# Attention and MoE layer on one core: output projection centred ahead of time, two norms' variances from ScalarE's sums of squares, one key/value tile moved back to VectorE

## The chip, the core and the metric

The kernel runs on one core of a Trainium2 chip. The metric is the device time of one execution in microseconds (us), as the median of several. The engines are called as in the profile: PE (TensorE, with PEld for its weight loads), DVE (VectorE), ACT (ScalarE), POOL (GpSimd), and SP (SyncE, which issues most DMAs).

## The reference

Two batches of 512 tokens with 256 features go through two sandwich sublayers, each with a norm before it and another before its sum is added:

```python
x = x + _layernorm(attention(_layernorm(x)))
x = x + _layernorm(moe(_layernorm(x)))

# attention: 16 heads of 16, Q = relu(proj)*decay, K = relu(proj)*decay, V = proj
KV = einsum('bhnd,bhne->bhde', K, V);  Ksum = K.sum(axis=2)
Z = 1.0 / (einsum('bhnd,bhd->bhn', Q, Ksum)[..., None] + EPS)
out = einsum('bhnd,bhde->bhne', Q, KV) * Z
return einsum('bnm,dm->bnd', out, Wo) + bo

# moe: 32 experts of 96, top 8 of a softmax, glu = silu(g) * u, weighted sum of the down products
def _layernorm(x, eps=1e-05):
    m = mean(x); v = var(x)
    return (x - m) / sqrt(v + eps)
```

## The kernel before

All engines run programs written out by hand in one block; each engine takes its instructions in the order of the text, and semaphores join them. Tokens lie in 4 tiles of 128 partitions for each batch. Products are made with fp32 operands that are split into a high and a low part (three products for one), so PE does most of the time. After attention come 24 chunks of the experts for batch 0 and 24 for batch 1, a long, regular stretch in which PE is almost always at work. Before it stands the attention stage of both batches, which is interleaved: while batch 0 goes through its output projection, its norm, its sum and the norm ahead of the experts, PE makes batch 1's keys, values and queries.

What matters here is this interleaved stretch. Its steps, by engine:

- PE: `turn_rows(0)`, `projection(0)` (eight products of qT with the output weights `w_att[:, k, QKV:]`), `keys_values(1, ...)` of tiles 1 and 2, queries of part 0, tile 3, queries of part 1, then `states(1)`. `states` waits until all of batch 1's key/value tiles are out of PSUM, because its sums go to two of their banks. Then the turning of batch 0's expert input, numerators, routing, and the experts.
- DVE: adds the bias while it takes a result out of PSUM (`projection` L1044 for att, `keys_values` L997 for kv), takes each norm's statistics (`take_stats` L947, then `variance` L953 and L956, which gives vareps), centres the front two tiles (L976), and makes the sum x1 = att * rstd + x (`residual`, L981, in place in x_sb).
- ACT: centres the back two tiles (L735), applies relu and decay to the keys (`keys`, L757), copies the turned rows (L729), splits weights for the experts (L763).
- POOL: `inverse_root` (L339) raises vareps to the power -1/2. Key/value tile 2 of batch 1 (KV_POOL) goes another way than the others: ACT copies it raw out of PSUM (L859) and POOL adds the bias (L372).

The order on DVE around the change is given by these lines at its end; a step further down runs only when those before it are done:

```python
keys_values(1, range(1))
norm_projection(0, project=True)
center_projection(0)
keys_values(1, range(1, 2))
residual(0, range(TILES))
stats_x1(0, range(TILES))
variance(LN_X1[0])
keys_values(1, range(3, TILES))
expert_input(0)
states(1)
```

After the routing of batch 0, the combined weights go to DRAM and are spread back by twelve DMAs (L310) over the partitions of `turned`; the first products of the experts wait for them.

Of the kernel before, what the change touches and what calls it, by code (L numbers as in the profile page):

```python
# [12 lines left out]
P = 128  # L13
# [27 lines left out]
KV_POOL = 2  # L41
# [6 lines left out]
def attention_moe_kernel(nc, x, w_qkvo, bias_q, bias_rows, gate_w, ffn_w, c_cols, c_mats, c_sel, out):  # L48
# [5 lines left out]
    with ExitStack() as ctx:  # L54
# [3 lines left out]
        def sem(name):  # L58
            return ctx.enter_context(nc.semaphore(name))
# [28 lines left out]
        shift = sb("shift", [P, NORMS, TILES])  # L88
        neg_half = sb("neg_half", [P, TILES])
# [96 lines left out]
        wo_in = sem("wo_in")  # L186
        mats_in = sem("mats_in")
# [32 lines left out]
        kv_biased_pool = sem("kv_biased_pool")  # L220
        kv_raw = sem("kv_raw")
# [109 lines left out]
        def _(pool):  # L331
# [19 lines left out]
            def step(j, s, gu=None, dn=None):  # L351
# [3 lines left out]
                if dn is not None:  # L355
# [15 lines left out]
            pool.wait_ge(kv_raw, 1)  # L371
            nc.gpsimd.tensor_tensor(kv[:, 1, KV_POOL, :, 0:P], kv[:, 1, KV_POOL, :, 0:P],  # L372
                                    bias_sb[:, 0:2 * D_MODEL].rearrange("p (m e) -> p m e", e=P),
                                    ALU.add).then_inc(kv_biased_pool, 1)
# [26 lines left out]
        def _(pe):  # L401
# [87 lines left out]
            def states(b):  # L489

                pe.wait_ge(kv_biased, TILES + (TILES - 1) * b)
                if b == 1:
                    pe.wait_ge(kv_raw, 1)
                for t in range(TILES):
                    pe.wait_ge(k_ready, TILES * b + t + 1)
                    for m in range(KD):
                        mm = product(state_bank(b, m)[:, 0:P + 1], kv[:, b, t, m, 0:P],
                                     kv[:, b, t, KD + m, :], t == 0, t == TILES - 1)
                mm.then_inc(state_psum, 1)
# [12 lines left out]
            def projection(b, tiles=range(TILES)):  # L512

                pe.wait_ge(wo_in, 16)
                for t in tiles:
                    pe.wait_ge(oT_ready, KD * b + t // 2 + 1 if WIDE[b] else KD * (b + 1))
                    c = t * D_MODEL % 512 if ATT_BANKS[b].count(ATT_BANKS[b][t]) > 1 else 0
                    for k in range(KD):
                        mm = product(bank(ATT_BANKS[b][t])[:, c:c + D_MODEL],
                                     qT[:, b, k, t * P:(t + 1) * P], w_att[:, k, QKV:], k == 0, k == KD - 1)  # L520
                    if last_in_bank(ATT_BANKS, b, t):
                        mm.then_inc(att_psum, 1)
# [202 lines left out]
        def _(act):  # L725
# [17 lines left out]

            def queries(b, parts=range(KD)):
                for m in parts:
                    act.wait_ge(q_psum, KD * b + m + 1)
                    nc.scalar.activation(qT[:, b, m, :], q_bank(b, m), ACT.Relu,
                                         bias=bq_sb[:, m:m + 1]).then_inc(q_ready, 1)

            def keys(b, tiles=range(TILES)):  # L750

                for t in tiles:
                    if b == 1 and t == KV_POOL:
                        act.wait_ge(kv_biased_pool, 1)
                    else:
                        act.wait_ge(kv_biased, TILES * b + t + 1 - (b == 1 and t > KV_POOL))
                    nc.scalar.activation(kv[:, b, t, 0:KD, 0:P], kv[:, b, t, 0:KD, 0:P], ACT.Relu,  # L757
                                         scale=cols[:, 0, t:t + 1]).then_inc(k_ready, 1)
# [62 lines left out]
            def center_last():  # L821

                for n, pair in zip(LN_LAST, (FRONT, BACK)):
                    act.wait_ge(shift_ready, n + 1)
                    for t in pair:
# [26 lines left out]
            split_gu(0, 0, 0)  # L852
            out_turned(qT, 0, 0, oT_psum, oT_ready, WIDE[0])
            keys(1, range(1))
            split_gu(1, 1, 1)
            center(LN_ATT[0], att[:, 0], rows(att, 0), att_back)
            keys(1, range(1, 2))
            act.wait_ge(kv_psum, TILES + KV_POOL + 1)
            nc.scalar.copy(kv[:, 1, KV_POOL, :, 0:P],  # L859
                           kv_bank(1, KV_POOL).rearrange("p (m e) -> p m e", e=P)).then_inc(kv_raw, 1)  # L860
# [70 lines left out]
        def _(dve):  # L931
# [106 lines left out]

            def projection(b, tiles):

                for t in tiles:
# [4 lines left out]

            def norm_projection(b, project=False):

                def ready(t):
                    if project and t + 1 < TILES:  # L1050
                        projection(b, range(t + 1, t + 2))
                    dve.wait_ge(att_biased, TILES * b + t + 1)

                if project:
                    projection(b, range(1))
                ln_stats(LN_ATT[b], rows(att, b), ready)
# [4 lines left out]
            def residual(b, tiles):  # L1061

                for t in tiles:
                    wait_centered(att_front, att_back, b, t)
                    add_normed(LN_ATT[b], t, x1[:, b, t, :], att[:, b, t, :], x_sb[:, b, t, :]).then_inc(x1_ready, 1)
# [4 lines left out]
            def expert_input(b):  # L1070
                dve.wait_ge(oT_psum, KD * (b + 1))
                ln_apply(LN_X1[b], y_sb[:, b], rows(x1, b), z_front)
# [142 lines left out]
            states(0)  # L1215
            dve.wait_ge(cols_in, 16)
# [3 lines left out]
            norm_projection(0, project=True)  # L1220
            center_projection(0)
            keys_values(1, range(1, 2))
            residual(0, range(TILES))
            stats_x1(0, range(TILES))
            variance(LN_X1[0])
# [107 lines left out]
```

## Time and profile before

| what | value |
|---|---|
| median of 3 runs | 262.97 us (262.85 to 263.42) |
| the profiled execution's own time | 263.61 us |
| its span in the profile | 261.7 us |
| mean granted TensorE clock | 0.995 |
| PE busy | 248.2 us (95%) |
| DVE busy | 170.7 us (65%) |
| ACT busy | 127.8 us (49%) |
| POOL busy | 127.6 us (49%) |

All times of rows are counted from the start of the span. Where a row merges several instructions (x4), its first number is the start of the first, its second the time that they cover together.

### The profile page before, as it was taken

The page shows a single profiled execution, that of the slowest core. Times are in us where ns is not written, and L with a number is a line of the kernel's source. Part 1 is how long each engine was busy: PE and PEld are TensorE (multiplying, and loading weights), DVE is VectorE, ACT ScalarE, POOL GpSimd, SP SyncE. Part 2 cuts the span into 40 slices and gives each one's busy share as a digit, 9 for nine tenths or more (in the row PEclk, how much of TensorE's full clock was granted, in tenths as well). Part 3 has the DMA queues.
Part 4 walks back from the last instruction along what each step waited for, and adds up shares of the span by engine and source line. Part 5 has one row for each costly group of instructions (what it writes and reads, how often), then busy time and mean ns, then how long its engine had stood idle before and what let it go on. Part 6 is the DMA issues. An engine that isn't in the chain of part 4 may idle for free.

```text
span 261.7 us, 3776 instructions
## 1 busy us (share of the span) xinstructions
PE 248.2 (95%) x1160; PEld 201.6 (77%) x1160; DVE 170.7 (65%) x355; ACT 127.8 (49%) x252; POOL 127.6 (49%) x115
## 2 busy tenths in 40 slices
PE   7999989996999899999999999999999999999991
PEld 1687868884787688788888888888888888888881
DVE  3776877384689856386666657876665665656646
ACT  3563343723463656466356364635535445455432
POOL 1421331131765575534665765566575565655712
PEclk9999999999999999999999999999999999999997
DMA  7999900075000000000000830110000000000002
GB/s 215 352 432 423 416 15 3 10 193 127 1 0 4 0 0 3 0 0 0 0 0 28 222 85 3 40 43 0 0 0 0 0 0 0 0 0 0 0 3 80
DMA packets 7453, 17.64 MB, mean 67 GB/s; under 512 B 1232, under 2 KB 4432, under 8 KB 6672
## 3 DMA queue, kind: packets, MB, share of 16 engines
q1 hardware_dynamic: 7168, 17.22, 19.7%
q10 hardware_dynamic: 272, 0.26, 0.3%
q8 instruction: 7, 0.11, 0.2%
q14 instruction: 6, 0.05, 0.1%
HBM read 16.29 MB, written 1.18 MB: 67 GB/s over the span
## 4 chain that ended last, share of the span: by engine, by line
PE 72%; DVE 12%; DMA 5%; issue 3%; ACT 3%; POOL 2%; SPq 1%; DVEq 0%; POOLq 0%; ACTq 0%
PE psum L414 43%; PE psum L403 26%; DMA turned<-comb_rows 3%; DVE glu L1116 2%; DVE stats L947 2%; DVE x_sb L981 2%; PE psum L429 2%; DVE glu L1120 1%; DMA x_sb<-in_x 1%; POOL rstd L339 1%; SPq L310 1%; DVE kv L997 1%; PE psum L609 1%; DMA comb_rows<-combT 1%; DVE mv L953 1%
## 5 line engine op out<-in xcount | busy, mean ns | idle before, releaser
L344 POOL TENSOR_TENSOR guL<-w_raw,guH 128x512 fp32r<-128x512 f32 x48 | 62.2, 1295 | 90.6 <-ACT guH L763 90.6
L414 PE MATMUL psum<-zH,guH 128*128 128x512 f32 x192 | 75.9, 396 | 1.4 <-POOL guL L344 1.4
L414 PE MATMUL psum<-zH,guL 128*128 128x512 f32 x192 | 74.8, 390 | 0.0
L800 ACT CAST split<-glu 128x512 fp32r<-128x512 f32 x48 | 29.8, 620 | 87.5 <-DVE glu L1120 76.0
L403 PE MATMUL psum<-split 128*128 128x512 f32 x270 | 68.7, 390 | 2.5 <-ACT split L800 2.5
L403 PEld LDWEIGHTS psum<-split 128*128 128x128 f32 x270 | 50.4, 188 | 13.6 <-issue 3.2
L348 POOL TENSOR_TENSOR split<-w_raw,split 128x256 fp32r<-128x256 f32 x47 | 52.6, 1118 | 15.7 <-ACT split L768 15.7
L414 PE MATMUL psum<-zL,guH 128*128 128x512 f32 x192 | 59.2, 389 | 0.0
L1110 DVE TENSOR_TENSOR split<-glu,split 128x512 fp32r<-128x512 f32 x48 | 33.2, 692 | 27.8 <-ACT split L800 27.6
L414 PEld LDWEIGHTS psum<-zH,guH 128*128 128x128 f32 x192 | 36.0, 188 | 9.9 <-issue 1.9
L414 PEld LDWEIGHTS psum<-zL,guH 128*128 128x128 f32 x192 | 36.0, 188 | 7.7
L414 PEld LDWEIGHTS psum<-zH,guL 128*128 128x128 f32 x192 | 36.1, 188 | 7.1
L1116 DVE TENSOR_TENSOR glu<-glu,kv 128x512 f32<-128x512 f32 x24 | 24.2, 1008 | 18.5 <-ACT glu L794 18.5
L1120 DVE TENSOR_TENSOR glu<-psum,glu 128x512 f32<-128x512 f32 x46 | 31.8, 692 | 4.8
L1116 DVE TENSOR_TENSOR glu<-glu,turned 128x512 f32<-128x512 f32 x22 | 20.9, 949 | 17.6 <-ACT glu L794 15.1
L794 ACT ACTIVATE glu<-psum 128x512 f32<-128x512 f32 x48 | 28.4, 594 | 5.7 <-PE psum L414 4.6
L763 ACT CAST guH<-w_raw 128x512 fp32r<-128x512 f32 (+1 forms) x48 | 29.6, 616 | 0.0
L768 ACT CAST split<-w_raw 128x256 fp32r<-128x256 f32 (+1 forms) x47 | 18.9, 402 | 1.1 <-PE psum L403 1.1
L339 POOL TENSOR_TENSOR rstd<-vareps,neg_half 128x4 f32<-128x4 f32 (+1 forms) x10 | 9.6, 958 | 18.8 <-DVE vareps L956 18.8
L403 PE MATMUL psum<-split,zH 128*128 128x512 f32 x32 | 9.0, 406 | 0.3 <-ACT zH L729 0.3
L947 DVE BATCH_NORM_STATS2 stats<-x_sb 128x6 f32<-128x256 f32 x16 | 5.9, 412 | 3.1 <-DMA x_sb<-in_x 3.1
L403 PE MATMUL psum<-zeros 128*128 128x512 bf16 x14 | 5.7, 560 | 1.9 <-DVE zeros L1173 1.2
(106 smaller groups left out, 195.7 us busy)
## 6 DMA issues: line engine op xcount, KB each, us to landing
w_raw<-in_ffn_w SPq DMA_DIRECT2D x6, 1536.0 KB, 16.4
w_att<-in_w_qkvo SPq DMA_DIRECT2D x4, 256.0 KB, 4.6
turned<-comb_rows SPq DMA_DIRECT2D x8, 128.0 KB, 4.7
turned<-comb_rows SPq DMA_DIRECT2D x4, 256.0 KB, 5.7
kv<-comb_rows SPq DMA_DIRECT2D x8, 128.0 KB, 4.4
kv<-comb_rows SPq DMA_DIRECT2D x4, 256.0 KB, 5.2
out<-att SPq DMA_DIRECT2D x8, 128.0 KB, 1.8
x_sb<-in_x SPq DMA_DIRECT2D x3, 256.0 KB, 4.7
```

The lines of the kernel that those rows point to most:

```text
L339: nc.gpsimd.tensor_tensor(rstd[:, n, tiles], vareps[:, n, tiles], neg_half[:, tiles], ALU.pow).then_inc(ln_rstd, 1)
L344: nc.gpsimd.tensor_tensor(guL[:, j, :], w_raw[:, c, 0:GU], guH[:, j, :], ALU.subtract).then_inc(guL_ready, 1)
L348: nc.gpsimd.tensor_tensor(dnL[:, j, :], w_raw[:, c, GU:W_CHUNK], dnH[:, j, :], ALU.subtract).then_inc(dnL_ready, 1)
L403: return nc.tensor.matmul(dst, lhs, rhs, start=start, stop=stop)
L414: mm = nc.tensor.matmul(dst, a, right[second], start=start and n == 0, stop=stop and n == last)
L763: nc.scalar.copy(guH[:, j, :], w_raw[:, c, 0:GU]).then_inc(guH_ready, 1)
L768: nc.scalar.copy(dnH[:, j, :], w_raw[:, c, GU:W_CHUNK]).then_inc(dnH_ready, 1)
L794: nc.scalar.activation(glu[:, j, :], bank(BANK_G + j), ACT.Silu).then_inc(silu_ready, 1)
L800: nc.scalar.copy(gluH[:, j, :], glu[:, j, :]).then_inc(gluH_ready, 1)
L1110: nc.vector.tensor_tensor(gluL[:, j, :], glu[:, j, :], gluH[:, j, :], ALU.subtract).then_inc(gluL_ready, 1)
L1116: nc.vector.tensor_tensor(glu[:, j, :], glu[:, j, :], weight_tiles[b][:, g, :], ALU.mult).then_inc(first_product, 1)
L1120: nc.vector.tensor_tensor(glu[:, j, :], bank(BANK_U + j), glu[:, j, :], ALU.mult).then_inc(glu_ready, 1)
```

## The change

- ACT takes each row of the output weights and the output bias, sums it (an activation with `accum_out`, scaled by -1/256), and adds the negated mean to it in place. PE's `projection` and DVE's `projection` wait for this. With weights and bias centred, att has a mean of zero over its features, so no centring of att follows for batch 0.
- Batch 0's norm of att: ACT squares each tile with a sum of squares (`square_projection`); DVE adds eps (`mean_squares`). No bn_stats, bn_aggr, shift or centring.
- Batch 0's norm of x1: the mean of x1 is the mean of the input, which is known from the first norm (`input_means`); ACT squares x1 minus this mean with a sum (`square_x1`).
- Key/value tile 2 of batch 1 is taken out by DVE like the others; ACT's copy and POOL's addition are gone.
- Batch 1's norms are as before.

```diff
@@ POOL
             inverse_root(LN_ATT[0])
-            pool.wait_ge(kv_raw, 1)
-            nc.gpsimd.tensor_tensor(kv[:, 1, KV_POOL, :, 0:P], kv[:, 1, KV_POOL, :, 0:P],
-                                    bias_sb[:, 0:2 * D_MODEL].rearrange("p (m e) -> p m e", e=P),
-                                    ALU.add).then_inc(kv_biased_pool, 1)
             inverse_root(LN_X1[0])
@@ PE
-                pe.wait_ge(kv_biased, TILES + (TILES - 1) * b)
-                if b == 1:
-                    pe.wait_ge(kv_raw, 1)
+                pe.wait_ge(kv_biased, TILES * (b + 1))
...
-                pe.wait_ge(wo_in, 16)
+                pe.wait_ge(wo_centered, KD)
@@ ACT
+            def center_output_weights():
+                act.wait_ge(wo_in, 16)
+                act.wait_ge(bias_in, 16)
+                rows_out = [w_att[:, k, QKV:] for k in range(KD)] + [bias_sb[:, 2 * D_MODEL:]]
+                for n, row in enumerate(rows_out):
+                    nc.scalar.activation(squares[:, n, :], row, ACT.Copy, scale=-1.0 / D_MODEL,
+                                         accum_out=wo_mean[:, n:n + 1]).then_inc(wo_summed, 1)
+                for n, row in enumerate(rows_out):
+                    act.wait_ge(wo_summed, n + 1)
+                    nc.scalar.activation(row, row, ACT.Identity, bias=wo_mean[:, n:n + 1]
+                                         ).then_inc(wo_centered if n < KD else bo_centered, 1)
+            def square_projection():
+                for t in range(TILES):
+                    act.wait_ge(att_biased, t + 1)
+                    nc.scalar.activation(squares[:, t, :], att[:, 0, t, :], ACT.Square, scale=1.0 / 16,
+                                         accum_out=mean_sq[:, 0, t:t + 1]).then_inc(att_squared, 1)
+            def square_x1():
+                act.wait_ge(shift_ready, LN_ATT[0] + 1)
+                for t in range(TILES):
+                    act.wait_ge(att_squared, t + 1)
+                    act.wait_ge(x1_ready, t + 1)
+                    nc.scalar.activation(squares[:, t, :], x1[:, 0, t, :], ACT.Square, scale=1.0 / 16,
+                                         bias=shift[:, LN_ATT[0], t:t + 1],
+                                         accum_out=mean_sq[:, 1, t:t + 1]).then_inc(x1_squared, 1)
...
             split_gu(0, 0, 0)
+            center_output_weights()
             out_turned(qT, 0, 0, oT_psum, oT_ready, WIDE[0])
             keys(1, range(1))
             split_gu(1, 1, 1)
-            center(LN_ATT[0], att[:, 0], rows(att, 0), att_back)
+            square_projection()
             keys(1, range(1, 2))
-            act.wait_ge(kv_psum, TILES + KV_POOL + 1)
-            nc.scalar.copy(kv[:, 1, KV_POOL, :, 0:P],
-                           kv_bank(1, KV_POOL).rearrange("p (m e) -> p m e", e=P)).then_inc(kv_raw, 1)
+            square_x1()
             keys(1, BACK)
@@ DVE
+            def input_means():
+                for n, pair in ((0, FRONT), (1, BACK)):
+                    r = slice(pair[0], pair[1] + 1)
+                    m = nc.vector.tensor_scalar(shift[:, LN_ATT[0], r], mv[:, LN_IN[n], r, 0], -1.0 / 16, None, ALU.mult)
+                m.then_inc(shift_ready, 1)
+            def mean_squares(n, which, squared):
+                dve.wait_ge(squared, TILES)
+                nc.vector.tensor_scalar(vareps[:, n, :], mean_sq[:, which, :], LN_EPS, None, ALU.add).then_inc(ln_var, 1)
...
             states(0)
+            input_means()
...
             keys_values(1, range(1))
-            norm_projection(0, project=True)
-            center_projection(0)
+            projection(0, range(TILES))
+            mean_squares(LN_ATT[0], 0, att_squared)
             keys_values(1, range(1, 2))
             residual(0, range(TILES))
-            stats_x1(0, range(TILES))
-            variance(LN_X1[0])
+            keys_values(1, range(2, 3))
+            mean_squares(LN_X1[0], 1, x1_squared)
             keys_values(1, range(3, TILES))
             expert_input(0)
```

How this moves instructions is seen best on DVE, from the last statistics of the projection to the taking out of batch 1's key/value tile 3. The names: kv is a key/value tile, att the projection, x_sb the sum x1, stats and mv the statistics, vareps what POOL waits for. Before:

```order
L947 BN_STATS stats<-att 128x6 [waits att_biased] x2
L953 BN_AGGR mv<-stats 128x2 [waits dve_local] x4
L956 TENSOR_SCALAR vareps<-mv 128x4 [waits dve_local]
L974 TENSOR_SCALAR shift<-mv 128x4
L976 TENSOR_SCALAR att<-att,mv 128x256 x2
L997 TENSOR_TENSOR kv<-psum,bias_sb 128x4x128 [waits kv_psum]
L981 SCALAR_TENSOR_TENSOR x_sb<-att,rstd,x_sb 128x256 [waits ln_rstd,att_front] x2
L981 SCALAR_TENSOR_TENSOR x_sb<-att,rstd,x_sb 128x256 [waits ln_rstd,att_back] x2
L947 BN_STATS stats<-x_sb 128x6 [waits x1_ready] x4
L953 BN_AGGR mv<-stats 128x2 [waits dve_local] x4
L956 TENSOR_SCALAR vareps<-mv 128x4 [waits dve_local]
L997 TENSOR_TENSOR kv<-psum,bias_sb 128x4x128 [waits kv_psum]
```

Ten of these twelve rows serve the two norms and the sum; the second kv row, tile 3's, stands behind them all. And now DVE's same stretch, with the kv row of tile 0 and the four att rows ahead of it:

```order
L1022 TENSOR_TENSOR kv<-psum,bias_sb 128x4x128 [waits kv_psum]
L1082 TENSOR_TENSOR att<-psum,bias_sb 128x256 [waits att_psum,bo_centered]
L1082 TENSOR_TENSOR att<-psum,bias_sb 128x256 [waits att_psum] x3
L1074 TENSOR_SCALAR vareps<-mean_sq 128x4 [waits att_squared]
L1022 TENSOR_TENSOR kv<-psum,bias_sb 128x4x128 [waits kv_psum]
L1006 SCALAR_TENSOR_TENSOR x_sb<-att,rstd,x_sb 128x256 [waits ln_rstd] x4
L1022 TENSOR_TENSOR kv<-psum,bias_sb 128x4x128 [waits kv_psum]
L1074 TENSOR_SCALAR vareps<-mean_sq 128x4 [waits x1_squared]
L1022 TENSOR_TENSOR kv<-psum,bias_sb 128x4x128 [waits kv_psum]
```

The statistics are gone from DVE, one kv row more stands there (tile 2, behind x1), and the last kv row (tile 3) now stands behind a wait for ACT's sums of x1.

On ACT, from the first split of expert weights (guH) to the keys of tiles 2 and 3. turned is the turned attention output that the projection reads. Now:

```order
L789 CAST guH<-w_raw 128x512 [waits ffn_in0]
L749 ACTIVATE squares,wo_mean<-w_att 128x256 [waits bias_in,wo_in]
L749 ACTIVATE squares,wo_mean<-w_att 128x256
L749 ACTIVATE squares,wo_mean<-bias_sb 128x256
L753 ACTIVATE w_att<-w_att,wo_mean 128x256 [waits wo_summed] x2
L753 ACTIVATE bias_sb<-bias_sb,wo_mean 128x256 [waits wo_summed]
L728 COPY turned<-psum 128x2x256 [waits oT_psum] x2
L783 ACTIVATE kv<-kv,cols 128x2x128 [waits kv_biased]
L789 CAST guH<-w_raw 128x512
L760 ACTIVATE squares,mean_sq<-att 128x256 [waits att_biased] x4
L783 ACTIVATE kv<-kv,cols 128x2x128 [waits kv_biased]
L769 ACTIVATE squares,mean_sq<-x_sb,shift 128x256 [waits x1_ready,att_squared,shift_ready]
```

Six instructions stand in front of the copies to turned that were not there, eight squares stand where two centrings, one copy out of PSUM and their waits stood. On POOL the only row that is gone is the addition of the bias to kv; on PE no product moved, only the semaphores of two waits differ.

## Rows read from the trace of the kernel before

**Rows 1.** The page: busy time of the engines; the granted clock and the DMA engines' share in 40 slices (tenths).
```profile
PE 248.2 (95%) x1160; PEld 201.6 (77%) x1160; DVE 170.7 (65%) x355; ACT 127.8 (49%) x252; POOL 127.6 (49%) x115
PEclk9999999999999999999999999999999999999997
DMA  7999900075000000000000830110000000000002
```

**Rows 2.** The chain of waits in order of time (start us, us, what), 30.8 to 39.
```profile
30.76 1.12 POOL rstd L339
...
32.39 2.20 DVE x_sb L981 x3
34.59 1.31 DVE stats L947 x4
...
36.22 0.17 DVE vareps L956
...
37.04 2.05 PE psum L403 x16
```

**Rows 3.** Timeline of PE, 25 to 40: start, us, instruction, idle before it and its releaser.
```profile
25.38 3.69 PE L403 MATMUL psum<-w_att,turned 128*128 128x256 f32 x16
...
35.30 0.61 PE L414 MATMUL psum<-zL,split 128*128 128x512 f32 x2
37.04 2.05 PE L403 MATMUL psum<-kv 128*128 128x129 f32 x16 [1.12 <-DVE kv L997]
```

**Rows 4.** Timeline of DVE in the same stretch.
```profile
28.25 0.42 DVE L1044 TENSOR_TENSOR att<-psum,bias_sb 128x256 f32<-128x256 f32 x1
...
29.11 0.42 DVE L1044 TENSOR_TENSOR att<-psum,bias_sb 128x256 f32<-128x256 f32 x1
...
30.51 0.17 DVE L956 TENSOR_SCALAR vareps<-mv 128x4 f32<-128x4 f32 x1
...
31.99 2.60 DVE L981 SCALAR_TENSOR_TENSOR x_sb<-att,rstd,x_sb 128x256 f32<-128x256 f32 x4
...
36.30 0.68 DVE L997 TENSOR_TENSOR kv<-psum,bias_sb 128x512 f32<-128x512 f32 x1
```

**Rows 5.** Line L981 from 33.1 on alone, and where two stand undisturbed (ns, min/median/max).
```profile
L981 DVE SCALAR_TENSOR_TENSOR x_sb<-att,rstd,x_sb x1: 1409/1409/1409, 33.2 to 33.2; 128x256 f32<-128x256 f32 x1
L981 DVE SCALAR_TENSOR_TENSOR x_sb<-att,rstd,x_sb x2: 478/480/483, 32.0 to 32.4; 128x256 f32<-128x256 f32 x2
```

**Rows 6.** Timeline of POOL.
```profile
32.97 1.35 POOL L372 TENSOR_TENSOR kv<-kv,bias_sb 128x512 f32<-128x512 f32 x1 [1.09 <-ACT kv L859]
```

**Rows 7.** Timeline of ACT.
```profile
21.21 0.61 ACT L763 CAST guH<-w_raw 128x512 fp32r<-128x512 f32 x1
24.65 0.59 ACT L729 COPY turned<-psum 128x512 f32<-128x512 f32 x1 [2.84 <-PE psum L429]
...
30.79 0.91 ACT L735 ACTIVATE att<-att,shift 128x256 f32<-128x256 f32 x2 [3.76 <-DVE shift L974]
...
34.35 0.51 ACT L757 ACTIVATE kv<-kv,cols 128x256 f32<-128x256 f32 x1 [1.46 <-POOL kv L372]
```

**Rows 8.** Lines of ACT: one instruction each (ns, min/median/max, when, form).
```profile
L781 ACT ACTIVATE expd<-shifted x1: 418/418/418, 47.1 to 47.1; 128x256 f32<-128x256 f32 x1
L768 ACT CAST split<-w_raw x2: 404/410/417, 43.5 to 53.1; 128x256 fp32r<-128x256 f32 x2
L832 ACT ACTIVATE scratch<-neg_half x1: 205/205/205, 2.5 to 2.5; 128x4 f32<-128x4 f32 x1
```

**Rows 9.** Issue of the output weights' DMA (L299) and its time to landing.
```profile
L299 SPq DMA_DIRECT2D w_att<-in_w_qkvo x1: 551/551/551, 6.5 to 6.5; - x1
...
DMA to landing us min/median/max: 5.2/5.2/5.2
```

**Rows 10.** The chain of waits from batch 0's combined weights to the first experts.
```profile
50.30 1.63 DMA comb_rows<-combT
...
55.15 7.70 DMA turned<-comb_rows
```

More of the change, by code:

```diff
@@ L40 @@
 QKV = 3 * D_MODEL
-KV_POOL = 2
 FRONT, BACK = (0, 1), (2, 3)
@@ L88, in attention_moe_kernel @@
         shift = sb("shift", [P, NORMS, TILES])
+        squares = sb("squares", [P, TILES, D_MODEL])
+        mean_sq = sb("mean_sq", [P, 2, TILES])
+        wo_mean = sb("wo_mean", [P, KD + 1])
         neg_half = sb("neg_half", [P, TILES])
@@ L186, in attention_moe_kernel @@
         wo_in = sem("wo_in")
+        wo_summed = sem("wo_summed")
+        wo_centered = sem("wo_centered")
+        bo_centered = sem("bo_centered")
+        att_squared = sem("att_squared")
+        x1_squared = sem("x1_squared")
         mats_in = sem("mats_in")
@@ L219, in attention_moe_kernel @@
         kv_biased = sem("kv_biased")
-        kv_biased_pool = sem("kv_biased_pool")
-        kv_raw = sem("kv_raw")
         k_ready = sem("k_ready")
@@ L752, in keys @@
                 for t in tiles:
[L753 to L756, printed above, removed]
+                    act.wait_ge(kv_biased, TILES * b + t + 1)
                     nc.scalar.activation(kv[:, b, t, 0:KD, 0:P], kv[:, b, t, 0:KD, 0:P], ACT.Relu,
@@ L1037, in attention @@
                 attention_rows(b, (2, 3), inverses(b, (2, 3), second))
+            def input_means():
[6 more added lines that the diff above has]
+                nc.vector.tensor_scalar(vareps[:, n, :], mean_sq[:, which, :], LN_EPS, None, ALU.add).then_inc(ln_var, 1)
             def projection(b, tiles):
+                dve.wait_ge(bo_centered, 1)
                 for t in tiles:
@@ L1045, in projection @@
                                             bias_sb[:, 2 * D_MODEL:], ALU.add).then_inc(att_biased, 1)
[L1047 to L1056, printed above, removed]
             def center_projection(b):
@@ L1063, in residual @@
                 for t in tiles:
-                    wait_centered(att_front, att_back, b, t)
+                    if b == 1:
+                        wait_centered(att_front, att_back, 0, t)
                     add_normed(LN_ATT[b], t, x1[:, b, t, :], att[:, b, t, :], x_sb[:, b, t, :]).then_inc(x1_ready, 1)
@@ L1071, in expert_input @@
                 dve.wait_ge(oT_psum, KD * (b + 1))
-                ln_apply(LN_X1[b], y_sb[:, b], rows(x1, b), z_front)
+                if b == 1:
+                    ln_apply(LN_X1[b], y_sb[:, b], rows(x1, b), z_front)
+                    return
+                n = LN_X1[0]
+                dve.wait_ge(ln_rstd, n + 1)
+                nc.vector.scalar_tensor_tensor(shift[:, n, :], shift[:, LN_ATT[0], :], 16.0, rstd[:, n, :],
+                                               ALU.mult, ALU.mult).then_inc(shift_ready, 1)
+                for t in FRONT:
+                    nc.vector.tensor_scalar(y_sb[:, 0, t, :], x1[:, 0, t, :], mv[:, LN_IN[0], t, 0:1], rstd[:, n, t:t + 1],
+                                            ALU.subtract, ALU.mult).then_inc(z_front, 1)
             def choose(b):
```

## The prediction, made before the changed kernel ran

> **What bounds the kernel now.** I read the page first: PE is busy for 95% of the span and its granted clock is at the full level (2.4 GHz) in every slice but the last [rows 1]. So only what closes a gap of PE, or takes away work of PE, can shorten the time; the change takes no product away. The second view is the chain of waits, which tells where PE's start is set by others. Between 30.8 and 37.0 us it doesn't run over PE: it goes through POOL's root for the norm of att, DVE's sums x1, their statistics, vareps and the taking out of kv tile 3, and only then to PE's states [rows 2]. The third is PE's timeline: from 25.38 on it works without a gap to 35.30 + 0.61 = 35.91 (the end of the last queries), then it idles for 1.12 until 37.04, released by DVE's kv row [rows 3]. This one gap is all that the change can win, unless it makes the work ahead of 35.91 start earlier, and that starts with the projection at 25.38, which waits for the turned attention output and not for a norm. The reader is to keep two numbers: PE can begin its states at 35.91 at the earliest, and begins them at 37.04.
>
> That kv row, 36.30 to 36.98, starts late only because it stands on DVE behind the norm of x1 [rows 4]; its product was finished long before (queries of some 1.5 us lie between it and 35.91). And the x1 rows themselves are slow: undisturbed one takes 0.48, with starts 0.40 apart, but the fourth takes 1.41, from 33.18 on, while POOL adds the bias to tile 2 from 32.97 to 34.32 [rows 5, 6]. The four cover 2.60 where 3 x 0.40 + 0.48 = 1.68 would do [rows 4].
>
> The Trainium skill (SBUF — State Buffer, Who interferes with whom) says that a VectorE instruction with two SBUF inputs contends with a GpSimd instruction that reads SBUF; these rows agree. If the slow row had another cause and stayed, the four would end 0.92 later, and the sum below would lose some 0.05, since ACT is nearly as late.
>
> **The change, part by part.** Let r be what an activation's sum (`accum_out`) costs on ACT on top of the activation. No row of before has one. From below r is 0 (the sum rides along). From above I take 0.5, one whole 128x256 activation again (rows of 0.42 to 0.50, [rows 7, 8]). If it is read out by a small instruction of its own, the nearest row is the smallest of ACT, a 128x4 activation of 0.205 [rows 8]; I take **r = 0.20**, as it is the only thing of that size. A 256-column activation takes 0.42 without and 0.50 with a pointer bias, and the next starts 0.08 ahead of its end (two cover 0.91) [rows 7, 8].
>
> *Centring weights and bias.* Three sums and three additions on ACT, in the gap between 21.82 and 24.65 [rows 7]. The weights landed at 6.5 + 5.2 = 11.7 [rows 9]. Sums: 3 x (0.32 + 0.20) = 1.56, by the copy's 0.404 [rows 8]; additions: 3 x 0.42 = 1.26. From 21.74 they end at about 24.6, just when the turned output comes at 24.65. Cost: 0 to 0.1, and all beyond r = 0.20 delays the projection by 3 x the excess. The gap has no slack left.
>
> *The norm of att.* DVE's last addition starts at 29.11 and ends at 29.53, as before. ACT squares tiles as they come (one each 0.86, by DVE's starts at 28.25 and 29.11 [rows 4]), so only the last counts: 29.53 + 0.05 + 0.42 + 0.20 = 30.20, vareps at 30.25 instead of 30.51 [rows 4]. Statistics, shift and centring (L947, L953, L974, L976) go away; on DVE they are covered by POOL's root, on the path they save these 0.26. From vareps to the first x1 it was 31.99 - 30.51 = 1.48 [rows 4], most of it the root of 1.12 [rows 2]. So x1 starts at 31.73. Tile 1's kv (0.68) fits below the root, as the centring did.
>
> *x1.* Without POOL's addition, four rows end at 31.73 + 1.68 = 33.41. Tile 2's kv, 0.68, follows on DVE beside ACT's squares and costs nothing; if ACT were done sooner it would be what is late next.
>
> *The norm of x1.* ACT gets the first x1 at 32.21 and then needs 0.42 + 0.20 = 0.62 for each, slower than DVE's 0.40: ACT ends at 32.26 + 4 x 0.62 + 0.08 = 34.82. DVE: vareps at 34.87, kv tile 3 0.08 later [rows 2, 4], 34.95 to 35.63. PE could begin its states at 35.68, but its queries end at 35.91, so PE itself is the bound, with 0.2 to spare. The keys of tiles 2 and 3 (L757) are then queued behind the squares, at 34.9 and 35.7; PE reaches tile 2 a microsecond after it begins. POOL's second root ends near 36.1, and DVE's and ACT's expert inputs are ready by 38.0, when PE's states end (37.04 + 2.05 - 1.1) [rows 3].
>
> *The means of the input*: two tiny DVE rows (vareps with 0.17 is the nearest, [rows 4]) after the states of batch 0, while DVE waits for numerators; nothing.
>
> *POOL's and ACT's rows for tile 2* (1.35 for POOL's [rows 6]) leave engines that had idle time there; their worth is the x1 row above.
>
> **Sum:** states start at 35.91 + 0.05 instead of 37.04: -1.08; centring, late by 0.0 to 0.2: +0.1. Net -0.98. Behind that nothing is tied to the absolute time: PE's next products, the routing and the spreading of weights (1.63 and 7.70 in the chain [rows 10]) move as one piece. The profiled execution has 263.61, so 262.6 by it; it lies 0.64 above the median of 262.97, and so the median becomes 262.97 - 0.98 = **262.0**.
>
> **The rivals.** (1) *ACT's sums become the bound*, r between 0.24 and 0.36. For r = 0.20 + e the start of the states is 35.6 + 8e (4e for four squares of x1, e for the last one of att, 3e for the centring). Past e = 0.04 this is later than 35.91. At r = 0.28 PE starts at 36.24, a gain of 0.8; at r = 0.32 at 36.56, a gain of 0.5. That gives 262.2 to 262.6. For it: the thin slack at 24.65 and at 35.91; against: only small terms are open.
>
> The Trainium skill (ScalarE: Activation LUTs, Rules for kernel authors) would leave additions and multiplications to VectorE rather than ScalarE. That is this rival seen from the rule: four statistics rows take 1.31 on DVE's part of the chain [rows 2], and four squares would take 2.48 on ACT.
>
> (2) *Slower: the sums cost a whole pass more.* By the same formula the gain is gone at 37.04, e = 0.18, r = 0.38. At r = 0.5 the states start at about 38.0: the projection waits 0.8 for its turned rows and its weights, and each x1 square takes 0.92. That is 1.0 slower, 263.9. For it: no row shows such a sum; against: the smallest instruction there costs 0.205.
>
> (3) *The gain is taken back.* The 7.70 of the spreading DMAs [rows 10] could land at another time than the order of issue says, and PE could wait longer there. Against: the load of expert weights is over by then (the DMA engines are idle from 33 us on, [rows 1]), and the DMAs wait for the combined weights alone. That gives about 262.9. The same time comes out if the gap before the states is held by something else than DVE's kv row, such as the keys of tile 3, which ACT makes in 0.51 after it [rows 7]; but PE started before that row ended.
>
> **How the numbers follow.** Forecast (0.75 to 1.15 gained): 0.60. Rival 1: 0.20, of which two thirds are over the bound. Rival 3 or no effect: 0.10. Rival 2: 0.10. The range goes from 261.7 (the full gap, nothing lost, and 0.15 for the scatter of the medians) to 262.9 (rival 3), leaving out rival 2 and a gain beyond the gap. About 0.2% (0.53 us) is what a measurement of this kernel can tell from no change. Faster by more than that: 0.60 + 0.13 + some of rival 3's spread = 0.77; within: 0.14; slower: 0.09.
>
> **What would show it.** PE's idle time before the states falls from 1.12 to below 0.1, and they begin near 36.0. The four x1 rows cover about 1.7, none over 0.5. ACT's sums have a start-to-start time near 0.6 (0.5 in the centring), and the copy of the turned output starts within 0.1 of 24.65. vareps of x1 starts near 34.9 instead of 36.22. The forecast is wrong if ACT's squares end after 35.1, if the projection starts after 25.6, or if PE's later idle times grow by what was won.

## The result and the profile after

| | before | changed |
|---|---|---|
| median of 11 runs | 262.97 us (262.18 to 263.60) | 261.83 us (260.55 to 262.56) |
| the profiled execution's own time | 263.61 us | 262.04 us |
| its span | 261.7 us | 260.1 us |
| DVE, ACT, POOL busy | 170.7, 127.8, 127.6 us | 163.0, 133.9, 126.2 us |

The ratio is 0.9951 with a 95% interval from 0.9932 to 0.9970, so the kernel became faster by 0.8 to 1.8 us. The same kernel, measured again later (e9 below), gave 0.9940 (0.9918 to 0.9963). Forecast was 0.98 us. The median of 261.83 lies inside the forecast's range, but the ratio applied to 262.97 gives 261.68, just below its lower end of 261.7. By which side of the end it fell is luck, since the interval is half a microsecond wide to either side. That more was won than the closed gap isn't luck: the traces show it, and what follows looks for that rest.

The timeline of PE in the changed kernel, from the projection on (start, us, instruction, idle before it and its releaser), answers to [rows 3]:

```profile
25.38 3.69 PE L404 MATMUL psum<-w_att,turned 128*128 128x256 f32 x16
...
35.28 0.62 PE L415 MATMUL psum<-zL,split 128*128 128x512 f32 x2
35.74 1.95 PE L404 MATMUL psum<-kv 128*128 128x129 f32 x16
```

The projection starts to the hundredth where it did, and the states follow the queries without a gap. The idle time of 1.12 is gone.

The timeline of DVE, which answers to [rows 4]; the line numbers are those of the changed kernel:

```profile
30.11 0.17 DVE L1074 TENSOR_SCALAR vareps<-mean_sq 128x4 f32<-128x4 f32 x1 [0.57 <-ACT squares L760]
30.49 0.69 DVE L1022 TENSOR_TENSOR kv<-psum,bias_sb 128x512 f32<-128x512 f32 x1 [0.21 <-PE psum L404]
31.41 1.67 DVE L1006 SCALAR_TENSOR_TENSOR x_sb<-att,rstd,x_sb 128x256 f32<-128x256 f32 x4 [0.22 <-POOL rstd L344]
33.00 0.68 DVE L1022 TENSOR_TENSOR kv<-psum,bias_sb 128x512 f32<-128x512 f32 x1
34.12 0.17 DVE L1074 TENSOR_SCALAR vareps<-mean_sq 128x4 f32<-128x4 f32 x1 [0.44 <-ACT squares L769]
34.58 0.69 DVE L1022 TENSOR_TENSOR kv<-psum,bias_sb 128x512 f32<-128x512 f32 x1 [0.28 <-PE psum L404]
```

The four x1 rows cover 1.67 instead of 2.60. In the last row DVE, which had been late for tile 3 by 1.75 (before, the product ended at 34.55 and the row began at 36.30), now waits for it: the bracket names PE as releaser. The direction of this wait has turned round, and that is the plainest sign that PE is the bound up to here.

The row of vareps for x1 stands at 34.12 instead of 36.22, 2.10 earlier. Three things add up to this: the x1 rows start 0.58 earlier (31.41 for 31.99), they take 0.93 less, and from their end to vareps it is 1.04 instead of 1.63, since ACT squares each tile as soon as it is there. Of these 2.10 PE could use only its idle time of 1.12.

The timeline of ACT shows what `accum_out` is: an instruction of its own behind each activation. Two of the centring's sums, its last additions, and two squares of x1:

```profile
21.72 0.42 ACT L749 ACTIVATE squares<-w_att 128x256 f32<-128x256 f32 x1
22.03 0.19 ACT L749 ACTIVATION_READ_ACCUMULATOR squares<-w_att 128x1 f32 x1
22.13 0.41 ACT L749 ACTIVATE squares<-w_att 128x256 f32<-128x256 f32 x1
...
23.73 0.50 ACT L753 ACTIVATE bias_sb<-bias_sb,wo_mean 128x256 f32<-128x256 f32 x1
24.65 0.59 ACT L728 COPY turned<-psum 128x512 f32<-128x512 f32 x1 [0.42 <-PE psum L430]
...
32.01 0.51 ACT L769 ACTIVATE squares<-x_sb,shift 128x256 f32<-128x256 f32 x1 [0.28 <-DVE x_sb L1006]
32.43 0.18 ACT L769 ACTIVATION_READ_ACCUMULATOR squares<-x_sb,shift 128x1 f32 x1
32.52 0.50 ACT L769 ACTIVATE squares<-x_sb,shift 128x256 f32<-128x256 f32 x1
```

The read-out takes 0.19 as a row, but it starts ahead of the end of its activation, and the next starts ahead of its end. What counts is the distance of starts: 0.41 for a sum without a pointer bias (0.32 would be an activation alone, by the prediction's estimate from [rows 8]), 0.51 for a square of x1 (0.42 alone, a row of 0.50 less the overlap of 0.08). So r, the price of a sum, is 0.09, not 0.20. The centring was done at 24.23, and ACT still idled for 0.42 before the turned output came.

Last, the chain of waits around the states and the weights, which answers to [rows 2, 10]:

```profile
35.91 1.79 PE psum L404 x16
37.70 0.87 PE psum L430 x8
...
48.31 0.58 ACT combT L814
...
48.92 1.64 DMA comb_rows<-combT
...
53.77 7.40 DMA turned<-comb_rows
```

The states begin 37.04 - 35.91 = 1.13 earlier. The row of the combined weights (combT) began at 49.70 before and begins at 48.31 now: 1.39 earlier. The missing 0.26 is in the states themselves: their part of the chain is 1.79 long, and was 2.05.

### The profile page after: what moved, and what is told of

The parts are those of the page before. It is cut to its first block, busy times and chain, and to the rows that moved or that the text cites. A ratio compares the mean times of both kernels' runs of the same rounds, so it can differ in the third digit from the quotient of the medians.

```text
span 260.1 us, 3784 instructions
## 1 busy us (share of the span) xinstructions
PE 249.0 (96%) x1160; PEld 203.0 (78%) x1160; DVE 163.0 (63%) x339; ACT 133.9 (51%) x274; POOL 126.2 (49%) x114
## 4 chain that ended last, share of the span: by engine, by line
PE 78%; DVE 8%; DMA 5%; issue 3%; ACT 2%; POOL 2%; SPq 1%; POOLq 0%; DVEq 0%; ACTq 0%
PE psum L415 46%; PE psum L404 28%; DMA turned<-comb_rows 3%; PE psum L430 2%; DVE stats L972 1%; DMA x_sb<-in_x 1%; DVE x_sb L1006 1%; DVE glu L1153 1%; SPq L315 1%; POOL guL L349 1%; DVE glu L1157 1%; POOL rstd L344 1%; PE psum L608 1%; DVE kv L1022 1%; DMA comb_rows<-combT 1%
## 5 line engine op out<-in xcount | busy, mean ns | idle before, releaser
L1153 DVE TENSOR_TENSOR glu<-glu,kv 128x512 f32<-128x512 f32 x24 | 21.1, 881 | 21.3 <-ACT glu L820 21.3
L1153 DVE TENSOR_TENSOR glu<-glu,turned 128x512 f32<-128x512 f32 x22 | 20.2, 917 | 18.1 <-ACT glu L820 15.9
L404 PE MATMUL psum<-w_att,turned 128*128 128x256 f32 x32 | 7.3, 381 | 0.0
```

The lines of the kernel that those rows point to most:

```text
L404: return nc.tensor.matmul(dst, lhs, rhs, start=start, stop=stop)
L1153: nc.vector.tensor_tensor(glu[:, j, :], glu[:, j, :], weight_tiles[b][:, g, :], ALU.mult).then_inc(first_product, 1)
```

## The experiments

The theory is called "one gap": the time follows the moment at which PE can begin its states, which can't lie ahead of the end of its queries, and all behind it moves as a piece. One addition was made to it after the result, and only the forecast of e4 states it: the states themselves take 0.26 longer behind an idle PE. Its rivals say that each piece of work taken away has a share. All runs are compared with the kernel before on the same chip; its median was 262.98 beside e1 to e8, and 263.15 beside e9. Each run was executed 6 to 12 times.

| run | median, us | ratio to before, 95% interval |
|---|---|---|
| e1 tile 2 alone | 262.80 | 0.9999 (0.9981 to 1.0017) |
| e2 all but tile 2 | 261.83 | 0.9950 (0.9932 to 0.9968) |
| e3 x1's sums and tile 2 | 261.60 | 0.9940 (0.9917 to 0.9963) |
| e4 x1's squares twice | 263.49 | 1.0013 (0.9994 to 1.0033) |
| e5 filled wait | 261.50 | 0.9949 (0.9932 to 0.9966) |
| e6 batch 1 not centred | 261.74 | 0.9965 (0.9947 to 0.9982) |
| e7 batch 1 by sums too | 260.55 | 0.9907 (0.9882 to 0.9932) |
| e8 e7 with the filled wait | 260.55 | 0.9909 (0.9887 to 0.9930) |
| e9 the changed kernel again | 261.63 | 0.9940 (0.9918 to 0.9963) |

**e1: the kernel before, with key/value tile 2 on DVE and nothing else.**

```diff
             residual(0, range(TILES))
+            keys_values(1, range(2, 3))
             stats_x1(0, range(TILES))
```

and without ACT's copy (L859), POOL's addition (L372) and their waits.

> Theory 'one gap': the time follows the start of PE's states of batch 1, which follows DVE's taking out of tile 3, and never lies ahead of PE's own queries (35.9). Here only the key/value tile moves to DVE; statistics stay. x1's four rows fall from 2.60 to about 1.7, tile 2 adds 0.6 and the statistics stay at 1.7, so tile 3 is taken out from about 35.95 and the states start near 36.7: PE's idle time 0.75 instead of 1.12, 0.4 faster than before. Rival 'less work on DVE': this part adds a row to DVE, so it gives nothing or 0.2 slower.

The trace has it as "one gap" said. Timeline of DVE, then of PE:

```profile
31.97 1.67 DVE L966 SCALAR_TENSOR_TENSOR x_sb<-att,rstd,x_sb 128x256 f32<-128x256 f32 x4
33.56 0.69 DVE L982 TENSOR_TENSOR kv<-psum,bias_sb 128x512 f32<-128x512 f32 x1
...
35.95 0.68 DVE L982 TENSOR_TENSOR kv<-psum,bias_sb 128x512 f32<-128x512 f32 x1
```

```profile
36.69 2.05 PE L396 MATMUL psum<-kv 128*128 128x129 f32 x16 [0.81 <-DVE kv L982]
```

With POOL's addition gone no x1 row is slow: the 0.93 that the fourth one took too long in [rows 5] came from it. But DVE takes tile 2 itself for 0.6, so PE starts only 0.35 earlier. The time came out at 0.9999 of before, and can't tell 0.35 from nothing: an interval of plus and minus 0.5 us holds both 0.4 faster and no change. The trace decides here, the timing is inconclusive.

**e2: the whole change, but tile 2 on ACT and POOL as before.**

```diff
-            keys_values(1, range(2, 3))
```

with ACT's copy ahead of `square_x1()` and POOL's addition between its two roots.

> The whole change, but tile 2 goes through ACT's copy and POOL's addition as before. 'One gap': one or two x1 rows are slowed by POOL again (2.3 to 2.6 for the four), the squares end near 34.8 and tile 3 is out by 35.6, still ahead of 35.9: no idle time of PE, same as the changed kernel within 0.2, 1.1 faster than before. Rival 'the freed x1 rows are the gain': 0.7 to 0.9 of it is lost, 0.2 to 0.4 faster than before.

Timeline of DVE, then of PE:

```profile
31.28 2.62 DVE L1021 SCALAR_TENSOR_TENSOR x_sb<-att,rstd,x_sb 128x256 f32<-128x256 f32 x4 [0.22 <-POOL rstd L347]
34.63 0.17 DVE L1089 TENSOR_SCALAR vareps<-mean_sq 128x4 f32<-128x4 f32 x1 [0.73 <-ACT squares L778]
34.71 0.69 DVE L1037 TENSOR_TENSOR kv<-psum,bias_sb 128x512 f32<-128x512 f32 x1
```

```profile
35.18 0.62 PE L422 MATMUL psum<-zL,split 128*128 128x512 f32 x2
35.63 1.95 PE L411 MATMUL psum<-kv 128*128 128x129 f32 x16
```

The x1 rows are as slow as before (2.62), and it costs nothing: DVE is through with tile 3 at 35.40, the queries end at 35.80, and the time is that of the changed kernel. With the other parts in place the move of tile 2 adds nothing. A stall of 0.9 on DVE is worth nothing once DVE has the slack for it.

**e3: no centring of weights, statistics of att as before; only x1's variance by sums, and tile 2 on DVE.** The kernel of e1 with

```diff
-            stats_x1(0, range(TILES))
-            variance(LN_X1[0])
+            mean_squares()
```

and `square_x1()` on ACT behind `keys(1, range(1, 2))`, with the input's means in a tile of their own.

> No centring of weights, the norm of att with statistics as before; only x1's variance from ACT's squares, and tile 2 on DVE. 'One gap': x1 rows end near 33.6, squares near 34.3, tile 3 out by 35.2: no idle time of PE, same as the changed kernel within 0.2. Rival 'every part carries a share': the 0.3 to 0.6 that the sums of att win are missing, 0.5 to 0.8 faster than before.

Timeline of PE (in this execution the first of the attention's weights landed later, PE's first fp32 products began at 8.61 instead of 8.36, and all rows behind them stand 0.25 later):

```profile
35.54 0.62 PE L412 MATMUL psum<-zL,split 128*128 128x512 f32 x2
36.00 1.95 PE L401 MATMUL psum<-kv 128*128 128x129 f32 x16
```

No gap, and the time of the changed kernel. The weights' centring and the sums of att aren't needed for the gain; x1's sums close the gap from behind tile 2's move. As e2 shows the gap closed with the sums of att and x1 and without the move, there are two ways to be early enough, and being earlier than PE pays nothing. What both ways have in common is x1's sums. No run closes the gap without them, and none has them alone. An estimate from the rows: in e2 it is 1.50 from the end of the x1 rows (31.28 + 2.62) to the end of tile 3's (35.40); counted from the 34.59 at which the x1 rows of before end, that gives 36.09, some 0.2 behind PE's queries. So x1's sums would do most of it by themselves, and either of the other parts the rest. This wasn't run.

**e4: the changed kernel with each square of x1 made twice.**

```diff
+                    for n in range(2):
+                        if n:
+                            act.wait_ge(x1_first, t + 1)
-                    nc.scalar.activation(squares[:, t, :], x1[:, 0, t, :], ACT.Square, scale=1.0 / 16,
+                        nc.scalar.activation(squares[:, t, :], x1[:, 0, t, :], ACT.Square, scale=1.0 / 16,
```

> The changed kernel with each of x1's four squares made twice on ACT, some 4 x 0.5 = 2.0 more (the first set's results are overwritten). Squares end near 35.9, vareps at 36.1, tile 3 out from 36.2, states at 36.9 after an idle time of PE of 1.0: 1.0 to 1.4 slower than the changed kernel, about as before (1.0 if only the gap counts; 1.3 if the states also take 2.05 again behind an idle PE instead of 1.79 in the chain). Rival 'the time was won elsewhere': under 0.4 slower than the changed kernel.

The second pass with its wait costs 0.63 for each tile and not 0.5, so ACT is through with the squares at 36.54 instead of 34.10, and PE waits longer than before the change. Timeline of DVE, then of PE:

```profile
36.57 0.17 DVE L1079 TENSOR_SCALAR vareps<-mean_sq 128x4 f32<-128x4 f32 x1 [2.98 <-ACT squares L773]
36.65 0.68 DVE L1027 TENSOR_TENSOR kv<-psum,bias_sb 128x512 f32<-128x512 f32 x1
```

```profile
35.19 0.61 PE L416 MATMUL psum<-zL,split 128*128 128x512 f32 x2
37.39 2.05 PE L405 MATMUL psum<-kv 128*128 128x129 f32 x16 [1.58 <-DVE kv L1027]
```

The time is 263.49, 1.66 more than the changed kernel, and above the 1.0 to 1.4 that were expected, by that longer pass. The start of the states moved by 37.39 - 35.91 = 1.48, and they take 2.05 again; together 1.74. So the path is steep on the side of a late ACT, and the second effect, states that are 0.26 longer behind an idle PE, comes and goes with the gap.

**Why the states differ by 0.26.** The timeline of the weight loads. In the changed kernel:

```profile
35.06 0.41 PEld L415 LDWEIGHTS psum<-zL,split 128*128 128x128 f32 x2
35.51 1.99 PEld L404 LDWEIGHTS psum<-kv 128*128 128x128 f32 x16
```

The first load of the states begins at 35.51, while the queries' products run to 35.90. Before the change it began at 37.04, together with the first product. The products' rows, before and then in the changed kernel (ns, min/median/max):

```profile
L403 PE MATMUL psum<-kv x16: 273/275/377, 37.0 to 38.8; 128*128 128x129 f32 x16
```

```profile
L404 PE MATMUL psum<-kv x16: 273/275/276, 35.7 to 37.4; 128*128 128x129 f32 x16
```

Behind the idle time one of the sixteen products takes 0.10 longer than the rest; behind the queries none does, and the first one's row begins 0.16 before the queries' last row ends. Together these are the 0.26. That the loads beside a running product are the reason is read from the rows (the profile models the ends of products), and no run tests it by itself. That the 0.26 goes with the idle time is shown by all twelve traces: the seven others without the gap have 1.78 or 1.79 for the states in the chain, all four with it have 2.05, and batch 0's states, which stand behind an idle time of 0.28 at 17.15, have 2.05 in every trace.

**e5: eight products of zeros in PE's wait for the spread weights.** In the first trace of the changed kernel the granted clock fell behind this wait. By stretches of time (length, PE busy and instructions, PEclk, DMA share, GB/s):

```profile
62.00:65.00 3.00, 1.47 (x6) 0.99 0.00 1
65.00:68.00 3.00, 2.80 (x7) 0.50 0.00 0
68.00:71.00 3.00, 3.00 (x13) 0.94 0.00 0
```

0.50 is the level of 1.2 GHz. PE had idled for 2.24 ahead of 63.53. Twelve products took 4.37 in the chain, where they take 3.0 at the full clock. No such row stands in the profile of before, though its wait was longer (2.51). It doesn't look as if the change brought the fall, though. The three traces with a fall have a mean clock of 0.991 or 0.992 over the whole execution, those without it 0.994 or more; and a mean of 0.992 or less stands beside 20 of the 53 executions of the kernel before, as beside 9 of the changed kernel's 17.

```diff
             down(1, 1)
+            pe.wait_ge(att_biased, 2 * TILES)
+            for _ in range(8):
+                product(bank(7), zeros[:, 0:P], zeros[:, 0:512])
             down(0, 2)
```

> The changed kernel, with eight 512-column products of zeros put into PE's wait before the third down product (the wait for the spread weights, 61.3 to 63.5), on a free bank. The clock should stay at the full level behind the wait (it fell to 0.50 from 65 to 68 in the changed kernel's trace). Theory 'the stretch from 64 to 88 is paced by DVE, ACT and POOL with the norms of batch 1': PE gets through it sooner, but waits longer for POOL's guL near 82 to 88; same as the changed kernel within 0.2. Rival 'the clock's fall costs time': 0.6 to 1.6 faster than the changed kernel.

The clock stayed full in this trace, and none of the eight executions has a mean below 0.993. The ratio is 0.9949 against 0.9951. Each is known to about 0.5 us, so a cost of the fall near the rival's 0.6 or above is unlikely, and a small one can't be told. The traces say why it can't be large. From combT's start to POOL's guL that releases PE at step 9 (starts in the chain), less the length of the spreading DMAs' piece in the chain, it is nearly the same, with the fall or without:

| trace | clock fell | guL - combT | DMA piece | difference |
|---|---|---|---|---|
| before | no | 87.95 - 49.70 = 38.25 | 7.70 | 30.55 |
| changed | yes | 86.36 - 48.31 = 38.05 | 7.40 | 30.65 |
| e2 | yes | 86.11 - 48.21 = 37.90 | 7.33 | 30.57 |
| e4 | yes | 87.82 - 50.07 = 37.75 | 6.94 | 30.81 |
| e5, filled | no | 85.18 - 48.18 = 37.00 | 6.43 | 30.57 |
| e9 | no | 86.34 - 48.59 = 37.75 | 6.75 | 31.00 |

The traces left out, all without a fall, give 30.56 (e1), 30.99 (e3), 30.69 (e6) and 30.53 (the kernel before again). The spread of 0.5 doesn't go with the clock. Where the clock falls the chain does run over PE for a while (from 65.42 to 72.55 in the changed kernel), but the guL at its end comes no later than it does elsewhere. So between 64 and 88 the pace is set in the main by DVE, ACT and POOL, which make batch 1's norms beside the experts. A slow PE only waits less for guL: 0.5 in all with the fall, 1.4 without it (e9).

**e6: the changed kernel without the passes that centre batch 1's att.** With centred weights its mean is 0, and only the tiny shift row stays.

```diff
-                6: lambda: center(LN_ATT[1], att[:, 1], rows(att, 1), att_back),
...
-                center(LN_ATT[b], att[:, b], rows(att, b), att_front)
```

> The changed kernel without the centring passes of batch 1's att (two on DVE, two on ACT; with centred weights its mean is 0 anyway). 'Paced by DVE' says that the chain to the expert input of batch 1 gets shorter by DVE's two rows, 0.5 to 0.7, and the time by 0.3 to 0.6. Rival 'PE is the bound there, with a slow clock': same as the changed kernel within 0.2.

261.74, as the changed kernel: the 0.3 to 0.6 that "paced by DVE" promised didn't come. The rival's number is right and its reason is not: the clock was full in this trace. combT to guL less the DMA piece is 85.90 - 48.17 - 7.04 = 30.69, as with the centring. So these rows of DVE aren't on the path, although DVE is one of the engines that set the pace. Why they aren't was not separated; that they only filled time in which DVE would have waited is a guess.

**e7: both middle norms of batch 1 by ACT's sums too.** Statistics and aggregations of batch 1's att and x1 leave DVE:

```diff
-            take_stats(LN_ATT[1], rows(att, 1), range(TILES), lambda t: dve.wait_ge(att_biased, TILES + t + 1))
-                4: lambda: variance(LN_ATT[1]),
-                5: lambda: center_projection(1),
+                4: lambda: mean_squares(LN_ATT[1], 2, att_squared),
-                7: lambda: (stats_x1(1, BACK), variance(LN_X1[1])),
+                7: lambda: mean_squares(LN_X1[1], 3, x1_squared),
-                6: lambda: stats_x1(1, FRONT),
```

and ACT gets `square_projection(1)` ahead of its first high half, and `square_x1` in steps 6 and 7.

> Both middle norms of batch 1 by ACT's sums too: eight statistics and eight aggregations and the centring leave DVE (about 4.2), eight sums come to ACT (about 4.0). 'Paced by DVE': all of PE's waits between 80 and 90 go away, 1.0 to 1.4 faster than the changed kernel; less where the clock falls, since PE is then the bound. Rival 'ACT has no room there': its 4.0 delay the splits and the high halves, same or up to 1 slower.

260.55, 1.3 below the changed kernel (1.2 by the ratios, each known to some 0.6). The centring passes are gone here too, and e6 shows that they alone give nothing, so the gain is put down to the statistics. The chain of waits leaves DVE and POOL for good at 82.01 instead of 87.80:

```profile
79.32 0.40 DVE x_sb L1011
...
79.88 0.62 ACT guH L792
80.57 1.31 POOL guL L349
...
82.01 3.00 PE psum L415 x12
```

PE's waits for guL fall to 0.5 at a full clock, against 1.4 in e9. That explains 0.9 of the 1.3; the rest stays open.

**e8: e7 with the filled wait.**

> The batch-1 sums and the filled wait together. If the clock's fall costs nothing only while others pace the stretch, it must cost once they don't: this one 0.3 to 0.8 faster than the batch-1 sums alone, 1.4 to 1.9 faster than the changed kernel. Rival: same as the batch-1 sums alone within 0.2.

The same time as e7, and not the 0.3 to 0.8 less that were expected. As the clock didn't fall in e7's trace either (mean 0.998, and 0.994 or more in all its executions), this run doesn't say what a fall would cost there; it stays open.

**e9 and e10: the changed kernel and the kernel before once more.**

> The changed kernel once more, for a second trace. The combined weights are out of ACT (end of the combT row) by 48.9 as in the first trace, since nothing before it depends on chance; the chain of the spreading DMAs behind it lands within 6.6 to 7.7; the clock's fall near 65 may be there or not. Whatever it is, POOL's guL releases PE at 32.0 to 32.4 plus the DMA's landing time after the combT row's start. Ratio to before 0.993 to 0.997.

> The kernel before once more, for a second trace: an idle time of PE of 1.1 ahead of states that take 2.05, the fourth x1 row at 1.4 again beside POOL's addition, combT from 49.7; the spreading DMAs within 6.6 to 7.7, and no fall of the clock near 65 needs to be seen in it.

The chain in the changed kernel's second trace:

```profile
36.17 1.79 PE psum L404 x16
...
48.59 0.58 ACT combT L814
...
54.04 6.75 DMA turned<-comb_rows
```

The clock didn't fall. But combT ends at 49.17, and 48.9 had been expected, "since nothing before it depends on chance". That was wrong: here too the first weights landed later, and PE's queries ended at 36.17 instead of 35.91. (guL releases PE at 87.77, which is 32.43 behind combT's start and the DMA piece, at the very edge of what was expected.) The kernel before shows the same gap and the same long states (timeline of PE):

```profile
36.90 2.05 PE L403 MATMUL psum<-kv 128*128 128x129 f32 x16 [1.12 <-DVE kv L997]
```

Its queries end at 35.78, its combT begins at 49.57, and its DMA piece is 7.35. So what the second pair of traces shows at combT is 0.98, and not 1.39, because the two executions began differently. Counted from the end of the queries the pairs agree: combT begins 13.79 behind it in both traces of before, and 12.40 and 12.42 behind it in those of the changed kernel. That is 1.37 to 1.39, and this measure doesn't depend on when the weights landed.

Over all traces the DMA piece lies between 6.43 and 7.70 with the same twelve DMAs, so a single pair of executions can differ by 1.3 for that alone. The pair of first traces differs by 1.57: 1.39 up to combT, 0.30 of the DMA piece, and 0.10 the other way behind it.

## Why the prediction was wrong in its size, and where it was right

- **The gap as all that can be won.** Wrong, and this is the step that failed. The sum of the prediction prices the start of the states alone (-1.08) and takes the states and all behind them along as one piece with a fixed 2.05; the range's lower end is called the full gap with nothing lost. Behind a busy PE the states take 1.79 of the chain. The sum lacked a term of -0.26, put at nothing without a reason. With it the sum up to combT is 1.13 + 0.26 = 1.39, against the 0.98 of the forecast, and this fits the ratios of 0.9951 and 0.9940 (1.3 and 1.6 us).
- **The bound.** Right: the only gap that counts closed, 1.12 to nothing, and the states can't begin ahead of the queries. e2 and e3 end at the same place with different work on DVE.
- **The centring's 0.0 to 0.2.** Not paid: the centring was done at 24.23 and not at 24.6, ACT had 0.42 left, and the copy of the turned output began at 24.65 as forecast. The 0.1 taken for it and the 0.05 taken for the start made the forecast another 0.15 too small.
- **The price r of a sum.** Taken as 0.20, the smallest row of ACT. As a row it is that (0.19), but it moves the next start by only 0.09; rows on ACT overlap, and the prediction used the overlap for activations and not for this one. The Trainium skill (ScalarE: Activation LUTs, What ACT_TABLE_LOAD costs) has activations that follow one another overlap by about 93 ns. The traces agree, and show it for the read-out too: the one that starts at 22.03 ends at 22.22, and the next activation starts at 22.13. ACT was done at 34.10, not 34.82, and vareps stood at 34.12, not 34.87. The slack of 0.2 before the states was in truth 0.6, and it was then PE's own product that DVE waited for.
- **x1.** The start was forecast for 31.73 and came at 31.41, since POOL's root took 1.01 instead of 1.12 and vareps came at 30.11. The four rows took 1.67 (1.68 forecast), with POOL's addition as the cause, as e1 and e2 show. The prediction priced a slow row at some 0.05 of the time, and e2 shows that it costs nothing.
- **Rival 1 and rival 2** needed r above 0.24 and 0.38; r is 0.09. The four squares of x1 took 2.09 on ACT and not 2.48. e4 shows that the rivals' mechanism is real: once the squares are late for PE, they move the end one for one, and 0.26 more.
- **Rival 3**: nothing was taken back. But the DMAs' piece does scatter by 1.3, about as much as the change is worth.

## What to carry to other kernels

When a wait on the path goes away, price the rows behind it as they run behind a busy engine: PE's weight loads slip beside the last products, and a step that took 2.05 after an idle time takes 1.79. Ask of each part of a change whether it reaches the bound or overshoots it; of four parts here two different subsets gave the whole gain, both with x1's sums in them, and a stall of 0.9 on DVE could stay. Compare single traces from a point behind which both run alike (here the end of the queries), as the landing of the first weights alone moved everything by a quarter. Where the pace is set by the engines around PE, work must be taken from the chain that sets it (e7), and neither a faster PE (e5) nor just any work taken off such an engine (e6) helps.

## What the runs showed of the hardware

- An activation with `accum_out` is followed by a read-out of its own, 0.19 as a row for 128x1, which adds 0.09 to the distance of starts.
- Sixteen fp32 products of 129 columns, each with its own weights, took 1.79 of the chain behind a busy PE and 2.05 behind an idle one, be it idle for 0.28 or for 1.58.
- POOL's addition over 128x512 (1.20 to 1.35) made one of DVE's rows with two SBUF inputs take 1.4 instead of 0.48, in the kernel before and again in e2; without it none of the four x1 rows did in e1. The Trainium skill (SBUF — State Buffer, Who interferes with whom) says that a DVE row with two SBUF inputs contends with a GpSimd instruction that reads SBUF; the pairs before and e1, and e2 and the changed kernel, agree (2.60 and 1.67, 2.62 and 1.67).
- The granted clock fell to 0.50 behind a wait of PE of 2.0 to 2.2 in three traces (the changed kernel, e2, e4), and not in e3, e6, e7, e9 or the two of before with waits of 2.0 to 2.5. What decides it these runs don't show.
